# Attention with two normalised branches and routed experts: TensorE's side work spread in smaller pieces over sixteen units, with x and q prepared two batches ahead

## The edit

The pieces of TensorE's side work move. From the second batch on, units 0 and 1 carry k's halves, 2 and 3 the output projection's, 4 the bound, 5 to 8 one v matmul tile each, 9 and 10 half of h2's transposes each, 11 the logits, 12 and 13 half of x's transposes each and 14 and 15 the halves of q; x and q are now those of batch b+2, while k, v and the bound are those of b+1. In the first batch the old places stay, with the row maxima one unit earlier and the pieces of x and q for b+2 added. VectorE's order is changed to match, `residual1` is split into `gate_y` and `stats_x1`, GpSimd computes the reciprocal deviation for b+2 ahead of the values, and ScalarE's exponential of the router moves from the end of the batch to unit 12. The number of instructions' elements and the arithmetic are unchanged.

```diff
                                              s_ps[:, 2 * half:2 * half + 2, :], ACT.Exp).then_inc(s["exp_done"], 1)
-                if not first(b):
-                    router_exp(b.plus(-1))
+                    if u == 12 and not first(b):
+                        router_exp(b.plus(-1))
...
                     modulate2(pv)
+                if loads_ahead(b):
+                    rstd(ve1, rs1, mv1, b.plus(2).n, "aggr1", "ve1_done", "rstd1")
                 if not last(b):
...
                     residual(nx)
-                if loads_ahead(b):
-                    rstd(ve1, rs1, mv1, b.plus(2).n, "aggr1", "ve1_done", "rstd1")
...
-            def residual1(b):
+            def gate_y(b):
                 dve.wait_ge(s["y_done"], 2 * b.n + 2)
...
                                         ).then_inc(s["x1_ready"], 1)
+
+            def stats_x1(b):
                 dve.wait_ge(s["x1_ready"], b.n + 1)
...
                 hn, hp = not last(b), not first(b)
-                if hp:
-                    pv_out(pv, 3)
-                if hn:
+                ahead_of = b.plus(2)
+                if first(b):
                     modulate1(nx)
-                if hp:
-                    combine(pv, 3)
-                    attn_t_out(pv)
                 if hn:
...
                     q_square(nx)
-                pv_out(b, 0)
                 if hp:
-                    residual1(pv)
-                combine(b, 0)
+                    pv_out(pv, 3)
+                    combine(pv, 3)
+                    attn_t_out(pv)
+                if first(b):
+                    pv_out(b, 0)
+                    combine(b, 0)
                 if hn:
...
                     k_square(nx)
+                    split_k(nx)
                 if hp:
+                    gate_y(pv)
+                    pv_out(b, 0)
+                    stats_x1(pv)
+                    combine(b, 0)
                     ln2_apply(pv)
-                if hn:
-                    split_k(nx)
+                    if hn:
+                        bound(nx)
+                if loads_ahead(b):
+                    ln1(ahead_of)
                 pv_out(b, 1)
+                combine(b, 1)
                 if hn:
                     v_out(nx)
+                if first(b):
+                    ln1_apply(ahead_of)
                     bound(nx)
-                if hp:
-                    h2_t_out(pv, 0)
-                combine(b, 1)
                 if hn:
...
                 if hp:
+                    h2_t_out(pv, 0)
+                    if loads_ahead(b):
+                        ln1_apply(ahead_of)
                     logits(pv)
                 pv_out(b, 2)
+                combine(b, 2)
                 if loads_ahead(b):
-                    ln1(b.plus(2))
-                combine(b, 2)
+                    modulate1(ahead_of)
                 if hp:
                     router(pv)
-                if loads_ahead(b):
-                    ln1_apply(b.plus(2))
                 if last(b):
...
-            def transposes(bank, src, done):
-                for t in range(T):
+            def transposes(bank, src, done, part=None):
+                for t in range(T) if part is None else range(T)[half_tiles(part)]:
                     ins = nc.tensor.transpose(m_ps[:, bank, t * P:(t + 1) * P], src(t), ident)
-                ins.then_inc(s[done], 1)
-
-            def x_t(b):
-                pe.wait_ge(s["xhat_ready"], 4 * (b.n + 1))
-                transposes(0, lambda t: xhat[:, t, :], "xt_done")
+                if part != 0:
+                    ins.then_inc(s[done], 1)
+
+            def x_t(b, part=None):
+                if part != 1:
+                    pe.wait_ge(s["xhat_ready"], 4 * (b.n + 1))
+                    if b.at_least(3):
+                        pe.wait_ge(s["lg_turned"], b.n - 2)
+                transposes(0, lambda t: xhat[:, t, :], "xt_done", part)
...
-            def v_proj(b, part=None):
-                if b.at_least(2) and part != 1:
+            def v_proj(b, tiles=range(T)):
+                if b.at_least(2) and tiles[0] == 0:
                     pe.wait_ge(s["y_used"], b.n - 1)
-                for i in halves(part):
-                    for t in (2 * i, 2 * i + 1):
-                        ins = mm(m_ps[:, 1, t * D:(t + 1) * D], h_t[:, t * P:(t + 1) * P], wv_sb[:, :], start=True, stop=True)
-                    ins.then_inc(s["v_done"], 1)
+                for t in tiles:
+                    ins = mm(m_ps[:, 1, t * D:(t + 1) * D], h_t[:, t * P:(t + 1) * P], wv_sb[:, :], start=True, stop=True)
+                    if t % 2:
+                        ins.then_inc(s["v_done"], 1)
...
                     hold(pe)
-                    if b.at_least(2):
-                        pe.wait_ge(s["h2t_ready"], b.n - 1)
-                        hold(pe)
                     for h in range(H):
...
-            def h2_tr(b):
-                pe.wait_ge(s["h2_ready"], b.n + 1)
-                transposes(0, lambda t: h2e[b.par][:, t, 0:D], "h2t_done")
+            def h2_tr(b, part):
+                if part == 0:
+                    pe.wait_ge(s["h2_ready"], b.n + 1)
+                transposes(0, lambda t: h2e[b.par][:, t, 0:D], "h2t_done", part)
...
                 hn, hp = not last(b), not first(b)
-                x_at, q_at, k_at, v_at, bound_at, row_at = (3, 4, 6, 8, 10, 12) if first(b) else (0, 1, 5, 7, 9, 11)
+                k_at, bound_at, v_at, row_at = (6, 10, 8, 11) if first(b) else (0, 4, 5, 8)
+                v_tiles = (range(0, 2), range(2, 4)) if first(b) else [range(i, i + 1) for i in range(T)]
                 for u in range(UNITS):
...
                         scores(*nu, 1)
-                    if hn and u == x_at:
+                    if first(b) and u == 3:
                         x_t(nx)
-                    if hn and u - q_at in (0, 1):
-                        q_proj(nx, u - q_at)
-                    if hp and u in (3, 4):
-                        project(pv, u - 3)
+                    if first(b) and u in (4, 5):
+                        q_proj(nx, u - 4)
                     if hn and u - k_at in (0, 1):
                         k_proj(nx, u - k_at)
-                    if hn and u - v_at in (0, 1):
-                        v_proj(nx, u - v_at)
+                    if hp and u in (2, 3):
+                        project(pv, u - 2)
                     if hn and u == bound_at:
                         bounds(nx)
-                    if hp and u == 10:
-                        if hn:
-                            pe.wait_ge(s["bound_read"], nx.n + 1)
-                        h2_tr(pv)
+                    if hn and 0 <= u - v_at < len(v_tiles):
+                        v_proj(nx, v_tiles[u - v_at])
                     if hn and u == row_at:
                         row_maxima(nx)
+                    if hp and u in (9, 10):
+                        if hn and u == 9:
+                            pe.wait_ge(s["bound_read"], nx.n + 1)
+                        h2_tr(pv, u - 9)
                     if hp and u == 11:
                         route(pv)
+                    if loads_ahead(b) and u in (12, 13):
+                        x_t(b.plus(2), u - 12)
+                    if loads_ahead(b) and u in (14, 15):
+                        q_proj(b.plus(2), u - 14)
...
```

## What the kernel has to compute

```
mod = (silu(c) @ wmod).reshape(8, 6, 1, 128)          # sa, ca, ga, sb, cb, gb
h = layernorm(x) * (1 + ca) + sa
Q, K, V = heads(h @ Wq.T + bq), heads(h @ Wk.T + bk), heads(h @ Wv.T + bv)
probs = softmax(einsum('bhqd,bhkd->bhqk', Q, K) / sqrt(8))
intervened = probs with key 0 set to 0, divided by its clipped sum
attn = einsum('bhqk,bhkd->bhqd', probs + 0.5 * (intervened - probs), V)
x = x + ga * (attn @ Wo.T + bo)
h = layernorm(x) * (1 + cb) + sb
route_prob = softmax(h @ Ws + bs).T;  vals, routes = top_k(route_prob, 512)   # over all 4096 tokens
out = (gelu(h[routes] @ W1 + b1) @ W2 + b2) * vals
x = x + gb * scatter_add(out, routes)
```

## Where the time went without the edit

| | |
|---|---|
| time, median of 3 runs | 479.22 us (478.39 to 479.82) |
| profiled execution: time, span | 480.21 us, 478.4 us |
| TensorE matmul busy | 373.7 us (78%) |
| VectorE busy | 305.5 us (64%) |
| ScalarE busy | 311.1 us (65%) |
| GpSimd busy | 198.8 us (42%) |
| exponentials of the attention (L450) | 252.7 us in 256 instructions, 25.1 us idle before them, 24.6 of it for TensorE's scores (L1413) |
| first and last exponential start | 26.7 us, 301.1 us |

### One profiled run, no edit

How to read it: one execution, slowest core, us unless ns; L and a number is a source line. 1 busy time by engine, 2 the same in 40 slices (tenths; PEclk the granted TensorE clock), 3 DMA queues, 4 the chain that set the end, 5 groups by cost and what they waited for, 6 DMA issues and landing times.

```text
span 478.4 us, 7412 instructions
## 1 busy us (share of the span) xinstructions
PE 373.7 (78%) x2382; PEld 136.5 (29%) x2382; DVE 305.5 (64%) x905; ACT 311.1 (65%) x393; POOL 198.8 (42%) x190
## 2 busy tenths in 40 slices
PE   3969999899899899899999999420127896888740
PEld 2413223223233232233233122200016453443320
DVE  4785858859859859769769555679985462441100
ACT  1369999898999998999998999225504242223310
POOL 6428225325224234234235012010007678888754
PEclk9979999999999999999999999755556899788985
DMA  4502403223233133133122200131003445554422
GB/s 112 156 3 68 109 6 91 69 73 97 58 87 83 57 103 82 55 105 83 66 70 69 72 22 1 58 108 36 1 1 85 117 95 96 105 97 71 93 23 22
DMA packets 40719, 33.52 MB, mean 70 GB/s; under 512 B 4420, under 2 KB 38500, under 8 KB 40676
## 3 DMA queue, kind: packets, MB, share of 16 engines
q1 hardware_dynamic: 34532, 26.56, 19.7%
q0 software_dynamic: 6144, 6.43, 8.2%
HBM read 11.70 MB, written 8.52 MB: 42 GB/s over the span
## 4 chain that ended last, share of the span: by engine, by line
PE 36%; DVE 22%; POOL 13%; issue 12%; ACT 10%; DMA 4%; POOLq 1%; DVEq 0%; ACTq 0%
PE pv_ps L1427 15%; PE s_ps L1413 10%; ACT probs L450 10%; POOL out L699 8%; POOL qk_aug L685 4%; DVE qk_aug L1146 4%; PE m_ps L1341 2%; DVE k_rest L773 2%; PE m_ps L1437 2%; DMA out<-more,idx_out 2%; PE m_ps L1325 2%; DVE k_part L775 2%; PE m_ps L1348 2%; DVE xhat L734 2%; DVE kf L781 1%
## 5 line engine op out<-in xcount | busy, mean ns | idle before, releaser
L450 ACT ACTIVATE probs<-s_ps 128x1024 f32<-128x1024 f32 x256 | 252.7, 1024 | 25.1 <-PE s_ps L1413 24.6
L1427 PE MATMUL pv_ps<-probs,v_aug 128*32 128x512 f32 x1024 | 137.2, 608 | 0.1
L1413 PE MATMUL s_ps<-qk_aug 64*128 64x512 bf16 x512 | 100.6, 392 | 11.8 <-ACT probs L450 8.3
L1413 PEld LDWEIGHTS s_ps<-qk_aug 64*128 64x128 bf16 x512 | 24.7, 93 | 150.3 <-ACT probs L450 119.5
L699 POOL DMA_INDIRECT out<-more,idx_out x32 | 53.4, 1669 | 15.3 <-issue 8.8
L685 POOL DMA_INDIRECT qk_aug<-h_rows,idx_in x32 | 34.5, 1078 | 57.2 <-issue 54.2
L857 DVE STREAM_TRANSPOSE pv_sb<-pv_ps 128x512 f32<-128x512 f32 x32 | 22.7, 710 | 26.3 <-PE pv_ps L1427 26.0
L567 POOL TENSOR_SCALAR ve<-mv 128x4 f32<-128x4 f32 x15 | 3.4, 228 | 69.7 <-DVE mv L743 68.6
L1608 PE MATMUL pv_ps<-probs,more 128*128 128x512 f32 x56 | 31.5, 713 | 0.0
L586 POOL CAST q_part<-qf 128x512 bf16<-128x512 f32 x7 | 7.5, 1067 | 56.3 <-DVE qf L766 56.3
L1427 PEld LDWEIGHTS pv_ps<-probs,v_aug 128*32 128x32 f32 x1024 | 20.2, 108 | 30.5 <-issue 29.3
(11 more groups left out here) (202 smaller groups left out, 569.8 us busy)
## 6 DMA issues: line engine op xcount, KB each, us to landing
qk_aug<-q_part SPq DMA_DIRECT2D x48, 128.0 KB, 2.4
qk_aug<-k_part SPq DMA_DIRECT2D x48, 128.0 KB, 2.4
h_rows<-h2e SPq DMA_DIRECT2D x8, 528.0 KB, 3.2
more<-in_w SPq DMA_DIRECT2D x16, 256.0 KB, 3.5
x_in_sb<-in_x SPq DMA_DIRECT2D x8, 256.0 KB, 3.3
out<-x SPq DMA_DIRECT2D x8, 256.0 KB, 2.3
qk_aug<-h_rows,idx_in POOLq DMA_INDIRECT x32, 2.8
out<-more,idx_out POOLq DMA_INDIRECT x32, 3.4
```

The lines of the kernel that those rows point to most:

```text
L450: nc.scalar.activation(probs[u % 4][:, 2 * half:2 * half + 2, :], s_ps[:, 2 * half:2 * half + 2, :], ACT.Exp).then_inc(s["exp_done"], 1)
L1413: ins = mm(s_ps[:, 2 * half + j, :], k_aug[b.par][rows_of, pair_of, kt * P:(kt + 1) * P], q_aug[b.par][rows_of, pair_of, :], start=True, s ...
L1427: ins = mm(pv_ps[32 * j:32 * j + VC, hg % 2, :], v_aug[b.par][:, kt, hg * HG + j, :], probs[u % 4][:, j, :], start=kt == 0, stop=kt == T - ...
```

## A guess before measuring

From the second batch on, ScalarE's exponentials and, unit by unit, TensorE's work bind the loop. Savings of 9.0, 2.4 and 0.3 less 0.7 give 11.0 us, less 1.5 for waits: 469.5 us predicted, between 466.5 and 475.5.

## Measured

Run time went up by 0.69%.

The changed kernel takes 481.38 us (480.83 to 483.33, 6 runs) against 477.99 us (477.02 to 479.82, 6 runs) for the kernel before on the same chip: a ratio of 1.0069, 95% interval 1.0049 to 1.0090. It is slower by 3.4 us, where 9.7 us of gain were forecast.

What follows compares the result with a forecast made beforehand.

Steps and rivals of the forecast that it cites:

- late hand-offs: Waits where VectorE's h2, logits, x's modulation and q come just in time; 1.5 us taken off the gain.
- the last two: Last two of the eight batches: the seventh was to save 2.4 us, the last 0.3 us.
- the change in the first batch: First batch: was to pay 0.7 us for two more halves of q.
- A steady batch: Batch from the second on: about 33.2 us instead of 34.96, as 30.9 + 2.1 + 0.2; five batches save 1.8 each.
- Half projections: Attention-loop units carrying half a projection: 2.28 us against 1.93, so 0.35 us per half piece.
- A single v tile: The four v matmuls go into units with about 0.3 us of room; two halves, 0.7 us a batch, go.
- four transposes: x's four transposes in one unit cost some 0.3 us a batch, which goes when they move into units with room.
- TensorE's stand for the maximum of the bounds: At h2's transposes: TensorE stands 0.68 us for VectorE; the 1.0 us those transposes cost a batch was to go.
- batch 6: The seventh batch, with no x and q to prepare: was to save 2.4 us.
- The rival named in the prediction: Four VectorE hand-offs 0.7 us late in six batches: 17 us, about 485 us; chance of any slower result 0.09.

## Afterwards

### Why the prediction was wrong

The forecast was 469.5 us, 9.7 us faster than 479.22 (its terms, 11.0 us of gain less 1.5 for late hand-offs, give 9.5); measured was 481.38 against 477.99 us. Over the eight batches the traces are 14.7 us away from the forecast gain of 11.0: 6.6 in the first batch, 6.5 in the five steady ones behind it and 1.7 in the last two. So two steps failed, and the first is what made the kernel slower than the one before.

**The main cause of the slowdown is a stand of TensorE in the first batch.** The prediction priced the change in the first batch at 0.7 us, for two more halves of q, and put the wait there at nothing; the trace shows +7.27 us. The changed order of VectorE puts x's statistics and normalisation for batch 2 and the second group's combination ahead of the bound (v's bias stood there before, too), and TensorE asks for the bound's flag one unit earlier. The flag is written at 56.90 us instead of 54.14, TensorE stands 4.46 us, and the matmuls behind run at a granted clock of 0.51 for 5.96 us; the same ones take 3.33 us at full clock once the bound is read earlier, so this costs 2.6 us. The added pieces themselves cost some 0.5 us, so that term was sized well. With the bound read first and the row maxima put back by a unit, the changed kernel takes 476.88 us, 4.5 us less, and is 0.2% faster than the kernel before (0.9981, interval 0.9967 to 0.9995). With the late bound and the earlier row maxima put into the kernel before, and none of the other moves, it takes 487.01 us instead of 477.56; there the normalisation also waits 3.86 us for GpSimd. The step that failed: the first batch was priced by the pieces added, and its own order of VectorE, which the diff shows line by line, was not followed in time.

**A steady batch was forecast at 33.2 us and takes 34.43.** This step failed whatever the first batch does: without the stand the kernel is still 7 us above the forecast. Half projections were priced rightly: 2.27 us for such a unit, 2.28 forecast. Four terms were not.

- A single v tile was to fit into the about 0.3 us that a unit has left. It takes 0.42: two tiles together take 0.64, so a tile is 0.22 and a piece costs a fixed 0.20 besides. The unit is then 0.32 + 0.42 + 0.32 + 1.00 = 2.06 us. Against the 1.95 of the forecast (1.93, and 0.2 us of overhead over ten light pieces), four units of v lose 0.44 us a batch. The trace shows the cutting as work: TensorE is busy 33.97 us in a batch, and 33.59 with v back in halves. That batch takes 34.84 us, so the tiles gain 0.41 where 0.7 was forecast. The Trainium skill ("TensorE: Matmul & The Clock Gate", section "The mechanism" of the part on packing small matmuls) says that weight loads overlap with running matmuls only where their row groups differ; the fixed 0.20 us would fit a first load that nothing hides, but no run here isolates it.
- Likewise four transposes take 0.59 us and two 0.37, a unit of 2.01. Four such units lose 0.24 us a batch against 1.95.
- The router's exponential, moved to unit 12, waits 0.36 us for VectorE's logits and makes that unit 2.36 us. One unit later, a batch takes 34.10 us and the kernel 479.31 us, so the place costs 0.33 us a batch. The prediction took the move as free.
- The output projection, one unit earlier and behind another order of VectorE, waits for VectorE's transposed attention: its unit takes 146.77 - 144.24 = 2.53 us, 0.25 more than with the piece alone. This is read from the trace and was not tried by itself.

Together these are 0.44 + 0.24 + 0.33 + 0.25 = 1.26 us, about the 1.23 between 34.43 and 33.2. The last two are late hand-offs, 0.58 us a batch or 2.9 us in five; the 1.5 us that the prediction took off for such waits in the whole kernel were too few. The trace of the kernel before would have warned: TensorE was busy 33.51 us in one of its batches, so a batch of 33.2 us was shorter than the work of its busiest engine.

**What held.** TensorE's stand for the maximum of the bounds ahead of h2's transposes went, as said. The steady batches became faster, by 0.5 us each, and batch 6, which has no x and q to prepare, by 1.47 (2.4 forecast). The rival named in the prediction, four of VectorE's hand-offs coming 0.7 us late in each of six batches, was right in kind, but its largest instance was in the first batch, where the order of VectorE is another one.

### What to carry to other kernels

Filling idle slots of an engine with smaller pieces pays only up to that engine's busy time, and here each cut had a fixed price (0.20 us for a piece of v): price the smallest piece from a row of its own size, not as a fraction of a larger one, and compare the forecast with the busiest engine's time. Follow a changed order through the first and last rounds separately, by the time at which each hand-off is ready and asked for; one stand there can outweigh the gain of all steady rounds, the more so as TensorE came back from the long ones here at half clock. An instruction that waits on a chain of another engine can be worth moving one slot later than the slot in which it just fits: the router's exponential gained 0.33 us a batch that way.

### What the runs showed of the hardware

Where TensorE's queue loads a value that decides a branch, the matmuls behind it wait: in the changed kernel 4.46 us passed without a matmul while ScalarE stood idle for the next scores, and 1.39 us of it (56.90 to 58.29) after the flag was written. From the start of that load to the next matmul 1.2 us passed (57.1 to 58.29), and as much with the bound read first, where the flag had been written 1.3 us ahead of the load (55.2 to 56.37); TensorE was without work for 0.65 us of that. After stands of 4.46 and 8.38 us TensorE was granted 0.51 of its clock, its lower level of 1.2 GHz, for nearly 6 us; after stands of 0.65 and 1.27 us it stayed at 1.00. In a steady batch a v matmul of one 128x128 tile took TensorE 0.42 us and two together 0.64; two transposes took 0.37 us and four 0.59.
